# A four-layer graph kernel: one vector addition behind both low parts, softmax's subtraction on another engine, the last layer's third weights split and held still

## Chip, core and metric

One core of one Trainium2 chip runs the whole program in one launch. The metric is device time in microseconds, the median of several executions; each profile is one execution of its own.

## What is computed

`x` holds 64 graphs of 128 nodes with 128 features; `adj` is one 128x128 adjacency for all. Four layers follow each other, each ending in a residual and a normalisation over the features:

```python
x = _layernorm(x + L0(x, adj))          # two products with adj, then four LSTMs over windows of nodes
x = _layernorm(x + L1(x, adj))          # aggregation, W1, batch norm, relu, W2, batch norm
x = _layernorm(x + L2(x, adj, src, dst))  # attention over 256 edges
x = _layernorm(x + L3(x, adj, adj))     # three products with weights and with adj*adj

# L2, on the 256 edges
e = einsum(leaky_relu(Q[src] + K[dst]), a) + log(adj[src, dst] + 1e-8)
ex = exp(e - segment_max(e)[src]); attn = ex / segment_sum(ex)[src]
Y = segment_sum(attn * V[dst]); return Y @ W_out.T

# L3
h = relu((adj*adj) @ (x @ W1)); h = relu((adj*adj) @ (h @ W2)); return (adj*adj) @ (h @ W3)
```

W1 is 128x256, W2 256x512 and W3 512x128 in the last layer.

## The kernel before

The 64 graphs are worked in 16 groups of four, so a tile is 128 partitions by 512 columns (GN). Every stage is a software pipeline in slots: an engine's program for slot i holds the steps of several groups, each so many groups behind. Engines follow their own lists in order and meet at semaphores only, so the order written by hand is the order of the work. SyncE only loads and stores. Where more precision than a single pass is wanted and the data can be kept split, an operand is held as a high part (written by ScalarE from PSUM, `take_hi`, L124) and a low part (VectorE: PSUM minus high, `take_lo`, L127 to L131), and a product is `mm3`: high by high, high by low, low by high (L110 to L112). An unsplit fp32 product is issued as two instructions.

**Last steps of layer 1, first half (`l1_first`).** For group k: TensorE aggregates (`mm_each`, L118), ScalarE copies the result (L955), TensorE multiplies by W1 (L948), ScalarE adds a bias (L976, "kept"), VectorE takes statistics. Ahead of it VectorE adds the residual (L983), takes each graph's statistics (L988, L871), and GpSimd the inverse root. The normalisation of a group is done by ScalarE (L961, groups 0 to 10, after VectorE's small `shift`, L995) or by VectorE (L1011, groups 11 to 15). In ScalarE's slot 12 stands the logarithm of the edges' adjacency (L979), with an activation table of its own.

**Attention, first half (`l2_l3`, slots 0 to 18).** For group i ScalarE scales layer 1's output (`z`, L1316), TensorE transposes it back (L1254), VectorE adds it to x (L1419) and takes statistics (L1409, and `gather_rows`, L871), GpSimd makes the inverse root (L879, L881) and normalises (L1191, L1194); groups 1 and 3 are normalised by ScalarE (L1336), group 0 by VectorE. Three slots later TensorE transposes the group (L1239); ScalarE and VectorE split it (`d_xt`); one slot later TensorE makes queries and values into banks 2 and 3 (`mm3`, L110 to L112, operand `late`), which ScalarE copies (V, then q) and VectorE subtracts from (V, then q, L131). The banks are free for the next slot's product when both low parts are there. The edge scores follow (L1229, L1230, L1327, L1275). In VectorE's slot the order is: low part of V, `gather_rows`, low part of q.

**Softmax**, twice (for eight groups each), is laid over the slots: slot SOFT VectorE scans the maximum forwards, the next slot backwards (L1377), GpSimd subtracts it (L1205), ScalarE takes the exponential in the slot after (L1346), VectorE scans the sum and takes the reciprocal (L1388), GpSimd multiplies (L1209), TensorE transposes (L1300). SOFT is slot 14 and slot 22.

**Attention, second half (slots 19 to 36).** For group j TensorE gathers the values (L1268, L1269), VectorE weighs them (L1401), TensorE sums per node (L1292), ScalarE copies (L1351), TensorE multiplies by the output weights (L118), VectorE adds (L1452). Two groups later ScalarE normalises (L1358).

**Last layer (`l3`, from slot 37 on).** TensorE's step s of a group: (0) aggregate x, (1) W1, (2) aggregate, (3) W2 in four parts, (4) W3, "last" the third aggregation. The order in a slot, for all engines, is

```python
BEHIND = (0, 0, 0, 1, 1)
ORDER = [(0, 0), (3, 0), LAST, (3, 1), (1, 0), (1, 1), (3, 2), (3, 3), (2, 0), (2, 1), NEXT, (4, 0)]
...
            for b, ob in enumerate(group4(o)):
                c = slice(b * 128, (b + 1) * 128)
                for t in range(4):
                    last = nc.tensor.matmul(ob, h2[:, t, c], whole(m, "L3W3", t), start=t == 0, stop=t == 3)
```

Step (4), L1548, is an unsplit product with the data as the held operand. Steps 0, 2 and 4 leave split results (ScalarE L124, VectorE L131); steps 1 and 3 leave one fp32 tile (ScalarE, L1585). After LAST VectorE adds (L838) and takes statistics (L842, L871), GpSimd the inverse root (L879, L881), and one slot later (NEXT) VectorE writes the result (L1599), which SyncE stores.

Of the kernel before, what the change touches and what calls it, by code (L numbers as in the profile page):

```python
# [883 lines left out]
def l1_first(nc, m, ctx, at, cells, gate_act, h_hi, H_done):  # L884
# [29 lines left out]
    ON_ACT = 11  # L914
# [15 lines left out]
    def tensor(pe, k):  # L930
        if k < NG:
            if k < ON_ACT:
                pe.wait_ge(normed_a, k + 1)
            else:
                pe.wait_ge(normed_v, k + 1 - ON_ACT)
# [21 lines left out]
    def norm_a(act, g):  # L957
        act.wait_ge(shifted, g + 1)
# [39 lines left out]
    def vector(v, k):  # L998
# [7 lines left out]
        if ON_ACT <= k + 2 < NG:  # L1006
            n = k + 2
# [7 lines left out]
        if r.AHEAD <= g - 1 < ON_ACT:  # L1015
            shift(v, g - 1)
# [97 lines left out]
def l2_l3(nc, m, out):  # L1114

    with ExitStack() as ctx:
# [5 lines left out]

        V = sb("V", [128, 2, NG, GB, D], F32R)
# [15 lines left out]
        guard = sb("d_guard", [128, 1])  # L1140
        X = m.X[:, :, :].rearrange("p (g b) d -> p g (b d)", b=GB)
# [7 lines left out]
        rooted0, inverse0, normed_v = [sem(f"d_{n}") for n in ("rooted0", "inverse0", "normed_v")]  # L1149
# [13 lines left out]
        l3_tensor, l3_scalar, l3_vector, l3_gpsimd, l3_sync, L3_DEPTH = l3(nc, m, ctx, out, added2)  # L1163
        L3 = FIRST + NG + 2
        SLOTS = L3 + NG + L3_DEPTH
# [10 lines left out]
        with nc.Block() as block:  # L1176
# [5 lines left out]
            def _(pool):  # L1182
# [35 lines left out]
            def _(pe):  # L1218
                def slot(i, parity):
# [51 lines left out]
                    if live(i, 6):  # L1271
# [5 lines left out]
                        last.then_inc(scored, 1)  # L1277
                    if live(j, 2):
# [30 lines left out]
            def _(act):  # L1309
                def slot(i, parity):  # L1310
# [7 lines left out]
                    if i == 1:  # L1318
# [3 lines left out]
                        nc.scalar.activation(mv[:, 0:GB, 1], mv[:, 0:GB, 1], ACT.Sqrt, bias=guard[:, 0:1]).then_inc(rooted0, 1)  # L1322
                    if live(i, 6):
# [23 lines left out]
                    if live(j, 1):  # L1347
# [17 lines left out]
            def _(v):  # L1365
                def softmax(k, step):
# [45 lines left out]
                def slot(i, parity):  # L1412
                    u = (parity + 1) % 2
                    j = i - FIRST
                    if i >= L3:
# [65 lines left out]
def l3(nc, m, ctx, out, out_read):  # L1481
# [5 lines left out]
    def sem(name):  # L1487
        return ctx.enter_context(nc.semaphore(name))

    ax, h1, a1, h2, s3, res = over_pre2(nc, [  # L1490
        ("f_ax", [128, 2, GN], F32R), ("f_h1", [128, 2, GN], F32), ("f_a1", [128, 2, 2, GN], F32R),
        ("f_h2", [128, 4, GN], F32), ("f_s3", [128, 2, GN], F32R), ("f_res", [128, 2, GN], F32)])
    stats = sb("f_stats", [128, B, 6])
    mv = sb("f_mv", [128, B, 2])
    power = sb("f_power", [128, GB])
    X = m.X[:, :, :].rearrange("p (g b) d -> p g (b d)", b=GB)
# [4 lines left out]
    prod, hi, lo = [[sem(f"f_{n}{s}") for s in range(5)] for n in ("prod", "hi", "lo")]  # L1501
# [5 lines left out]
    BEHIND = (0, 0, 0, 1, 1)  # L1507
    PARTS = (1, 2, 2, 4, 1)

    RELU = (False, True, False, True, False)  # L1510
    BANK = ((0,), (1, 2), (3, 1), (4, 5, 6, 7), (5,))
    LAST_BANK = 3
# [154 lines left out]
```

## Time and profile before

| | |
|---|---|
| median of 3 executions | 801.12 us (800.83 to 802.17) |
| the profiled execution's own time | 800.9 us |
| its span in the profile | 799.2 us |
| TensorE, busy share of the span | 93% |
| VectorE | 67% |
| ScalarE | 58% |
| GpSimd | 26% |
| layer 0 and its LSTMs, layer 1's first residuals beside them | up to about 326 us |
| layer 1 | to 414 us |
| attention, first and second half | 414 to 497, to 563 us |
| last layer | 563 to 799 us |

The span runs from the first to the last instruction on the chip; 1.7 us of the execution's time lie around it. A timeline row reads: start, duration, engine, line, operation, out<-in, shape and count; in brackets, the engine's idle time ahead of it and what ended that. Neighbouring instructions of one line are merged, so a duration can be that of several. Matmuls are pipelined: the distance between two starts tells more than a duration.

### The profile page before, as it was taken

What the parts mean: (1) busy time and instruction counts of PE and PEld (TensorE: products, weight loads), DVE (VectorE), ACT (ScalarE), POOL (GpSimd) and SP (SyncE); (2) the same over time, 40 slices, a digit from 0 to 9 for tenths busy, and PEclk for the clock granted to TensorE, in tenths of its full rate; (3) what the DMA queues carried; (4) which work ended last, traced back from release to release, by engine and by line L of the source; (5) the groups of instructions that cost most, each with busy time, mean ns of one, the idle gap of its engine ahead of it and who ended that gap; (6) DMA issues with size and microseconds to landing.
All of it is one profiled execution on the core that took longest, in us unless ns stands there. A gap on an engine that the chain in (4) does not pass through costs nothing. (4 is left out here: it accounts for less than half of the span.)

```text
span 799.2 us, 12375 instructions
## 1 busy us (share of the span) xinstructions
PE 745.6 (93%) x4589; PEld 635.2 (79%) x4589; DVE 532.8 (67%) x1384; ACT 463.2 (58%) x819; POOL 209.4 (26%) x262
## 2 busy tenths in 40 slices
PE   6999999999999999996967998999799999999995
PEld 6899978899998878653426776888799999999894
DVE  3899766767777698998576887798334443434344
ACT  1766677667766657785856776356644444344441
POOL 3344422121110052861004774133101001010101
PEclk9999999999999999999886999999999999999998
DMA  5211080000000000000000000000000000000001
GB/s 166 89 60 59 14 239 2 0 1 1 1 1 1 1 0 2 1 0 1 0 0 1 2 1 1 1 2 0 2 1 14 14 27 14 27 14 27 14 27 40
DMA packets 16779, 17.40 MB, mean 22 GB/s; under 512 B 1616, under 2 KB 11472, under 8 KB 16720
## 3 DMA queue, kind: packets, MB, share of 16 engines
q1 hardware_dynamic: 16720, 16.61, 7.0%
q8 instruction: 37, 0.61, 0.3%
q14 instruction: 22, 0.18, 0.1%
HBM read 12.41 MB, written 4.19 MB: 21 GB/s over the span
## 5 line engine op out<-in xcount | busy, mean ns | idle before, releaser
L758 ACT ACTIVATE gates<-ps,lbias 128x512 f32<-128x512 f32 (+1 forms) x252 | 147.7, 637 | 14.7 <-PE ps L112 11.2
L368 POOL TENSOR_TENSOR H<-hf,H 128x512 fp32r<-128x512 f32 (+1 forms) x36 | 50.1, 1393 | 177.8 <-DVE H L538 177.8
L110 PE MATMUL ps<-H,lstm 128*128 128x512 f32 (+1 forms) x252 | 94.3, 374 | 0.5 <-ACT gates L758 0.5
L1585 ACT ACTIVATE f_h<-ps 128x512 f32<-128x512 f32 x96 | 57.5, 599 | 64.0 <-PE ps L112 61.0
L112 PE MATMUL ps<-H,lstm 128*128 128x512 f32 (+1 forms) x252 | 92.7, 368 | 0.0
L111 PE MATMUL ps<-H,lstm 128*128 128x512 f32 (+1 forms) x252 | 92.6, 368 | 0.0
L749 ACT ACTIVATE tanc<-cell 128x512 f32<-128x512 f32 (+1 forms) x72 | 41.9, 582 | 67.8 <-DVE cell L601 56.7
L131 DVE TENSOR_TENSOR f_a<-ps,f_a 128x512 fp32r<-128x512 f32 x32 | 22.1, 692 | 84.1 <-ACT f_a L124 84.1
L532 DVE TENSOR_TENSOR hf<-gates,tanc 128x512 f32<-128x512 f32 (+1 forms) x72 | 47.7, 663 | 38.5 <-ACT tanc L749 28.5
L1548 PE MATMUL ps<-whole,f_h 128*128 128x128 f32 x512 | 59.9, 275 | 0.7 <-ACT f_h L1585 0.7
L1548 PEld LDWEIGHTS ps<-whole,f_h 128*128 128x128 f32 x512 | 58.5, 192 | 1.1 <-ACT f_h L1585 1.1
L879 POOL TENSOR_SCALAR f_mv<-f_mv 128x4 f32<-128x4 f32 x16 | 3.7, 231 | 207.0 <-DVE f_mv L871 207.0
L110 PE MATMUL ps<-hs,lstm 128*128 128x512 f32 (+1 forms) x144 | 52.0, 361 | 2.6 <-DVE hs L541 2.6
L110 PEld LDWEIGHTS ps<-H,lstm 128*128 128x128 f32 x252 | 47.5, 189 | 7.6 <-POOL H L368 0.9
L112 PEld LDWEIGHTS ps<-H,lstm 128*128 128x128 f32 x252 | 47.4, 188 | 7.7
L111 PEld LDWEIGHTS ps<-H,lstm 128*128 128x128 f32 x252 | 47.5, 189 | 6.7
L110 PE MATMUL ps<-f_a,late 128*128 128x512 f32 x128 | 51.3, 401 | 0.5 <-DVE f_a L131 0.5
L112 PE MATMUL ps<-hs,lstm 128*128 128x512 f32 (+1 forms) x144 | 51.4, 357 | 0.0
L111 PE MATMUL ps<-hs,lstm 128*128 128x512 f32 (+1 forms) x144 | 51.4, 357 | 0.0
L112 PE MATMUL ps<-f_a,late 128*128 128x512 f32 x128 | 50.5, 395 | 0.0
L111 PE MATMUL ps<-f_a,late 128*128 128x512 f32 x128 | 50.1, 391 | 0.0
L124 ACT ACTIVATE f_s<-ps 128x512 fp32r<-128x512 f32 x16 | 9.6, 597 | 48.6 <-PE ps L1548 48.6
(230 smaller groups left out, 1866.2 us busy)
## 6 DMA issues: line engine op xcount, KB each, us to landing
fc<-in_xt SPq DMA_DIRECT2D x16, 256.0 KB, 2.7
out<-f_res SPq DMA_DIRECT2D x32, 128.0 KB, 1.9
lraw<-in_lstm_w SPq DMA_DIRECT2D x8, 256.0 KB, 2.9
late_raw<-in_late_w SPq DMA_DIRECT2D x8, 96.0 KB, 3.1
whole<-in_whole_w SPq DMA_DIRECT2D x1, 576.0 KB, 3.7
gnn<-in_gnn_w SPq DMA_DIRECT2D x1, 192.0 KB, 2.4
row_i<-in_src SPq DMA_DIRECT2D x1, 128.0 KB, 3.2
bg0b<-in_bg SPq DMA_DIRECT2D x1, 64.0 KB, 3.0
```

The lines of the kernel that those rows point to most:

```text
L110: nc.tensor.matmul(out, wh, xh, start=start, stop=False)
L111: nc.tensor.matmul(out, wh, xl, start=False, stop=False)
L112: return nc.tensor.matmul(out, wl, xh, start=False, stop=stop)
L124: return nc.scalar.activation(out, psum, func)
L131: return nc.vector.tensor_tensor(out, psum, f32(hi), ALU.subtract)
L368: nc.gpsimd.tensor_tensor(lo_, cols(c, hf[:, c.q, 0:c.n]), f32(hi_), ALU.subtract).then_inc(H_done, 1)
L532: vec.tensor_tensor(hf[:, q, 0:c.n], gates[:, q, 3, 0:c.n], tanc[:, q, 0:c.n], ALU.mult).then_inc(h_raw, 1)
L749: nc.scalar.activation(tanc[:, c.q, 0:c.n], cell[:, c.q, 0:c.n], ACT.Tanh).then_inc(tanh_done, 1)
L758: nc.scalar.activation(gates[:, c.q, g, 0:c.n], ps[:, 4 * c.q + g, 0:c.n], ACT.Tanh if g == 2 else ACT.Sigmoid, bias=m.lbias[:, col:col + ...
L879: nc.gpsimd.tensor_scalar(var, var, EPS_NORM, None, ALU.add).then_inc(guarded, 1)
L1548: last = nc.tensor.matmul(ob, h2[:, t, c], whole(m, "L3W3", t), start=t == 0, stop=t == 3)
L1585: nc.scalar.activation(BUF[s][:, k, :], ps[:, BANK[s][k], :], ACT.Relu).then_inc(hi[s], 1)
```

## The change

Seven edits go together. In layer 1 ScalarE normalises groups 12 and 14 too. In attention's first half `gather_rows` stands behind both low parts. Softmax's subtraction of the maximum goes from GpSimd to VectorE, right behind the backward scan. An exponential of one column stands in ScalarE's slot 1, behind the square root. The last layer's first product, with its split, stands one slot earlier, into bank 7. Step 3 leaves split results (so VectorE takes four low parts more), W3 is split once in VectorE's slot 33 and is the held operand of step 4, whose result therefore comes out transposed: a new fp32 copy `t3` and a new step 5 of four transposes set it right. The last group's inverse root is taken by ScalarE and VectorE, with an early square root of one column.

```diff
-    ON_ACT = 11
+    ON_ACT = tuple(range(11)) + (12, 14)
...
     def norm_a(act, g):
-        act.wait_ge(shifted, g + 1)
+        act.wait_ge(shifted, len([n for n in ON_ACT if n <= g]))
...
-        if r.AHEAD <= k + 3 and k + 2 < ON_ACT:
+        if r.AHEAD <= k + 3 and k + 2 in ON_ACT:
             norm_a(act, k + 2)
...
-        if r.AHEAD <= g - 1 < ON_ACT:
+        if r.AHEAD <= g - 1 and g - 1 in ON_ACT:
             shift(v, g - 1)
...
-                        if i == SOFT[k] + 1:
-
-                            pool.wait_ge(soft, 5 * k + 3)
-                            nc.gpsimd.tensor_tensor(se[:, k, :], se[:, k, :], top[:, :], ALU.subtract).then_inc(lowered, 1)
...
+                    if i == L3 - 1:
+                        pe.wait_ge(attended, 2)
+                        l3_first[0](pe)
...
+                        nc.scalar.activation(early[:, :], guard[:, :], ACT.Exp).then_inc(early_exp, 1)
...
+                    if i == L3 - 1:
+                        l3_first[1](act)
...
+                        v.wait_ge(soft, 5 * k + 3)
+                        nc.vector.tensor_tensor(e, e, top[:, :], ALU.subtract).then_inc(lowered, 1)
...
+                    if live(i, 4):
+                        take_lo(nc, q[:, parity, LO, :, :], qvp[:, :, Q_, :], q[:, parity, HI, :, :]).then_inc(qvlo, 1)
                     if live(i, 1):
                         gather_rows(nc, v, mv, stats, i - 1, counted, gathered)
-                    if live(i, 4):
-                        take_lo(nc, q[:, parity, LO, :, :], qvp[:, :, Q_, :], q[:, parity, HI, :, :]).then_inc(qvlo, 1)
...
+                    if i == SPLIT:
+                        w = whole(m, "L3W3", 0, 4 * 128)
+                        nc.vector.tensor_copy(w3[:, HI, :], w).then_inc(split, 1)
+                        v.wait_ge(split, 1)
+                        nc.vector.tensor_tensor(w3[:, LO, :], w, f32(w3[:, HI, :]), ALU.subtract).then_inc(split, 1)
...
-    BEHIND = (0, 0, 0, 1, 1)
+    BEHIND = (0, 0, 0, 1, 1, 2)
...
+    RELU = (False, True, False, True, False, False)
+
+    WHOLE_F32 = (False, True, False, False, True, False)
+    BANK = ((0,), (1, 2), (3, 1), (4, 5, 6, 7), (5,), (3,))
...
-    ORDER = [(0, 0), (3, 0), LAST, (3, 1), (1, 0), (1, 1), (3, 2), (3, 3), (2, 0), (2, 1), NEXT, (4, 0)]
+    ORDER = [(0, 0), (3, 0), (5, 0), (3, 1), (1, 0), (1, 1), LAST, (3, 2), (3, 3), (2, 0), (2, 1), NEXT, (4, 0)]
...
+        elif s == 4:
+            for t in range(4):
+                c = slice(t * 128, (t + 1) * 128)
+                last = mm3(nc, o, w3[:, HI, c], w3[:, LO, c], h2[:, HI, t, :], h2[:, LO, t, :], t == 0, t == 3)
         else:
-            for b, ob in enumerate(group4(o)):
-                c = slice(b * 128, (b + 1) * 128)
-                for t in range(4):
-                    last = nc.tensor.matmul(ob, h2[:, t, c], whole(m, "L3W3", t), start=t == 0, stop=t == 3)
+            for ob, x in zip(group4(o), group4(t3)):
+                last = nc.tensor.transpose(ob, x, m.ident[:, :])
...
+        if i == NG + 1:
+            var = mv[:, (NG - 1) * GB:NG * GB, 1]
+            act.wait_ge(made, 2)
+            nc.scalar.activation(early[:, :], guard[:, :], ACT.Sqrt).then_inc(early_root, 1)
+            act.wait_ge(gathered, NG)
+            nc.scalar.activation(var, var, ACT.Sqrt, bias=guard[:, 0:1]).then_inc(rooted, 1)
...
+                        v.wait_ge(rooted, 1)
+                        nc.vector.reciprocal(var, var).then_inc(inverse, 1)
+                        v.wait_ge(inverse, 1)
```

## Rows read from the trace of the kernel before

**Rows 1.** Chain that ended last, the last layer: start, length, engine, output, line, count.

```profile
664.44 3.57 PE ps L1548 x32
...
676.50 1.78 PE ps L1538 x16
678.29 3.57 PE ps L1548 x32
```

**Rows 2.** Timeline of one slot of the last layer, TensorE and VectorE.

```profile
671.03 0.69 DVE L838 TENSOR_TENSOR X<-ps,X 128x512 f32<-128x512 f32 x1 [0.77 <-PE ps L112]
...
672.67 0.38 DVE L871 BATCH_NORM_AGGREGATE f_mv<-f_stats 128x2 f32<-128x6 f32 x4
...
673.59 0.39 PE L110 MATMUL ps<-f_a,late 128*128 128x512 f32 x1
...
676.34 0.49 PE L1538 MATMUL ps<-adj,f_h 128*128 128x128 f32 x3
```

**Rows 3.** Timeline of attention's first half, slots 6 to 10, four engines.

```profile
455.13 0.36 PE L110 MATMUL ps<-late,d_xt 128*128 128x256 f32 x1 [0.27 <-DVE d_q L131]
...
457.95 0.69 DVE L131 TENSOR_TENSOR V<-ps,V 128x512 fp32r<-128x512 f32 x1 [0.47 <-ACT d_q L124]
...
458.56 0.37 DVE L871 BATCH_NORM_AGGREGATE d_mv<-d_stats 128x2 f32<-128x6 f32 x4
...
458.85 0.66 DVE L131 TENSOR_TENSOR d_q<-ps,d_q 128x512 fp32r<-128x512 f32 x1
...
459.02 0.23 POOL L879 TENSOR_SCALAR d_mv<-d_mv 128x4 f32<-128x4 f32 x1 [1.03 <-DVE d_mv L871]
...
459.65 0.36 PE L110 MATMUL ps<-late,d_xt 128*128 128x256 f32 x1 [0.27 <-DVE d_q L131]
...
461.47 1.04 POOL L1194 TENSOR_TENSOR X<-X,d_mv 128x512 f32<-128x512 f32 x1
```

**Rows 4.** Timeline of slots 16 and 17, around the first softmax.

```profile
485.09 0.69 DVE L131 TENSOR_TENSOR V<-ps,V 128x512 fp32r<-128x512 f32 x1 [0.30 <-ACT d_q L124]
...
487.10 0.63 PE L1239 MATMUL ps<-ident,X 128*128 128x128 f32 x4 [1.46 <-issue]
...
487.69 0.28 PE L111 MATMUL ps<-late,d_xt 128*128 128x256 f32 x1
```

**Rows 5.** Timeline of layer 1's last groups: ScalarE, VectorE, TensorE.

```profile
363.46 1.28 ACT L979 ACT_TABLE_LOAD   x1
...
364.57 0.38 DVE L871 BATCH_NORM_AGGREGATE c_mv<-c_stats 128x2 f32<-128x6 f32 x4
...
365.17 0.58 ACT L955 ACTIVATE c_agg<-ps 128x512 f32<-128x512 f32 x1
...
368.19 1.88 PE L948 MATMUL ps<-c_agg,whole 128*128 128x512 f32 x4
```

**Rows 6.** Timeline of the end: step 4 of the last group, its last product, its result.

```profile
785.99 3.84 PE L1548 MATMUL ps<-whole,f_h 128*128 128x128 f32 x32 [0.69 <-ACT f_h L1585]
...
791.24 0.50 PE L110 MATMUL ps<-f_s,adj2s 128*128 128x512 f32 x1 [1.41 <-DVE f_s L131]
...
795.74 1.11 DVE L1599 TENSOR_SCALAR f_res<-X,f_mv 128x128 f32<-128x128 f32 x4 [0.48 <-POOL f_mv L881]
```

**Rows 7.** Timeline of the last layer's first steps, ScalarE and TensorE.

```profile
562.19 3.17 ACT L1358 ACTIVATE X<-X,e_below,mv 128x128 f32<-128x128 f32 x8
...
566.62 0.38 PE L110 MATMUL ps<-late,f_ax 128*128 128x256 f32 x1 [2.22 <-DVE f_ax L131]
```

**Rows 8.** Timeline of attention's first slots.

```profile
419.63 1.12 PE L1254 MATMUL ps<-ident,d_z 128*128 128x128 f32 x4 [1.24 <-ACT d_z L1316]
...
434.25 0.57 ACT L124 ACTIVATE V<-ps 128x512 fp32r<-128x512 f32 x1
```

**Rows 9.** Timeline of attention's second half, group 14.

```profile
553.25 0.68 DVE L1401 TENSOR_TENSOR e_av<-ps,attn 128x512 f32<-128x512 f32 x1
...
556.08 1.95 PE L1292 MATMUL ps<-srce,e_av 128*128 128x128 f32 x16
```

More of the change, by code:

```diff
@@ L931, in tensor @@
         if k < NG:
-            if k < ON_ACT:
-                pe.wait_ge(normed_a, k + 1)
+            on_act = len([g for g in ON_ACT if g <= k])
+            if k in ON_ACT:
+                pe.wait_ge(normed_a, on_act)
             else:
-                pe.wait_ge(normed_v, k + 1 - ON_ACT)
+                pe.wait_ge(normed_v, k + 1 - on_act)
             pe.wait_ge(gate_act, gates_all if k else gates_all - 4)
@@ L1005, in vector @@
             add(v, g)
-        if ON_ACT <= k + 2 < NG:
-            n = k + 2
+        n = k + 2
+        if ON_ACT[-2] - 1 <= n < NG and n not in ON_ACT:
             v.wait_ge(ready, n + 1)
@@ L1140, in l2_l3 @@
         guard = sb("d_guard", [128, 1])
+        early = sb("d_early", [128, 1])
         X = m.X[:, :, :].rearrange("p (g b) d -> p g (b d)", b=GB)
@@ L1147, in l2_l3 @@
         SUM_BANK, OUT_BANK = 6, 5
-        rooted0, inverse0, normed_v = [sem(f"d_{n}") for n in ("rooted0", "inverse0", "normed_v")]
+        rooted0, inverse0, normed_v, early_exp = [sem(f"d_{n}") for n in ("rooted0", "inverse0", "normed_v", "early_exp")]
         made, scaled, back, added, counted, gathered, guarded, ready, centred, normed, lowered_a, normed_a = [
@@ L1161, in l2_l3 @@
         SOFT = (NG // 2 + 6, NG + 6)
-        l3_tensor, l3_scalar, l3_vector, l3_gpsimd, l3_sync, L3_DEPTH = l3(nc, m, ctx, out, added2)
+        w3, l3_first, l3_tensor, l3_scalar, l3_vector, l3_gpsimd, l3_sync, L3_DEPTH = l3(nc, m, ctx, over_V, out, added2)
         L3 = FIRST + NG + 2
+        SPLIT = FIRST + NG // 2 + 6
+        split = sem("f_split")
         SLOTS = L3 + NG + L3_DEPTH
@@ L1495, in l3 @@
     power = sb("f_power", [128, GB])
+    guard = sb("f_guard", [128, 1])
+    early = sb("f_early", [128, 1])
+    rooted, inverse, early_root = [sem(f"f_{n}") for n in ("rooted", "inverse", "early_root")]
     X = m.X[:, :, :].rearrange("p (g b) d -> p g (b d)", b=GB)
@@ L1543, in product, with first_product, first_hi, first_lo @@
                            a1[:, HI, t, :], a1[:, LO, t, :], t == 0, t == 1)
-        else:
-            for b, ob in enumerate(group4(o)):
-                c = slice(b * 128, (b + 1) * 128)
-                for t in range(4):
-                    last = nc.tensor.matmul(ob, h2[:, t, c], whole(m, "L3W3", t), start=t == 0, stop=t == 3)
-        return last
+        elif s == 4:
+            for t in range(4):
+                c = slice(t * 128, (t + 1) * 128)
+                last = mm3(nc, o, w3[:, HI, c], w3[:, LO, c], h2[:, HI, t, :], h2[:, LO, t, :], t == 0, t == 3)
+        else:
+            for ob, x in zip(group4(o), group4(t3)):
+                last = nc.tensor.transpose(ob, x, m.ident[:, :])
+        return last
+    def first_product(pe):
+        pe.wait_ge(m.normed, 1)
+        product(0, 0, 0).then_inc(prod[0], 1)
+    def first_hi(act):
+        act.wait_ge(prod[0], 1)
+        take_hi(nc, pair(0, 0)[HI], bank(0, 0, 0)).then_inc(hi[0], 1)
+    def first_lo(v):
+        v.wait_ge(hi[0], 1)
+        h_, l_ = pair(0, 0)
+        take_lo(nc, l_, bank(0, 0, 0), h_).then_inc(lo[0], 1)
     def tensor(pe, i):
         for what in ORDER:
-            if what == NEXT:
+            if what == NEXT or (what, i) == ((0, 0), 0):
                 continue
@@ L1567, in tensor @@
             elif k == 0:
-                pe.wait_ge((hi if RELU[s - 1] else lo)[s - 1], count(s - 1, PARTS[s - 1] - 1, g))
+                pe.wait_ge((hi if WHOLE_F32[s - 1] else lo)[s - 1], count(s - 1, PARTS[s - 1] - 1, g))
             if (s, k) == (2, 0):
@@ L1579, in scalar @@
         for what in ORDER:
-            if what in (NEXT, LAST) or not live(i, BEHIND[what[0]]):
+            if what in (NEXT, LAST) or (what, i) == ((0, 0), 0) or not live(i, BEHIND[what[0]]):
                 continue
@@ L1583, in scalar @@
             act.wait_ge(prod[s], count(s, k, i - BEHIND[s]))
-            if RELU[s]:
-                nc.scalar.activation(BUF[s][:, k, :], ps[:, BANK[s][k], :], ACT.Relu).then_inc(hi[s], 1)
-            else:
-                take_hi(nc, pair(s, k)[HI], ps[:, BANK[s][k], :]).then_inc(hi[s], 1)
+            func = ACT.Relu if RELU[s] else ACT.Copy
+            if WHOLE_F32[s]:
+                nc.scalar.activation(single(s, k), ps[:, BANK[s][k], :], func).then_inc(hi[s], 1)
+            else:
+                take_hi(nc, pair(s, k)[HI], ps[:, BANK[s][k], :], func).then_inc(hi[s], 1)
+        if i == NG + 1:
[4 more added lines that the diff above has]
+            nc.scalar.activation(var, var, ACT.Sqrt, bias=guard[:, 0:1]).then_inc(rooted, 1)
     def vector(v, i):
@@ L1593, in vector @@
                     g = i - 3
-                    v.wait_ge(ready, g + 1)
+                    if g < NG - 1:
+                        v.wait_ge(ready, g + 1)
+                    else:
+                        var = mv[:, g * GB:(g + 1) * GB, 1]
+                        v.wait_ge(rooted, 1)
+                        nc.vector.reciprocal(var, var).then_inc(inverse, 1)
+                        v.wait_ge(inverse, 1)
                     wait(v, stored[g % 2], 32 * (g // 2))
@@ L1606, in vector @@
                     gather_rows(nc, v, mv, stats, i - 2, counted, gathered)
-            elif live(i, BEHIND[what[0]]) and not RELU[what[0]]:
+            elif live(i, BEHIND[what[0]]) and not WHOLE_F32[what[0]] and (what, i) != ((0, 0), 0):
                 s, k = what
@@ L1610, in vector @@
                 h_, l_ = pair(s, k)
-                take_lo(nc, l_, ps[:, BANK[s][k], :], h_).then_inc(lo[s], 1)
+                take_lo(nc, l_, ps[:, BANK[s][k], :], h_, relu=RELU[s]).then_inc(lo[s], 1)
     def gpsimd(pool, i):
         if i == 0:
+            nc.gpsimd.memset(guard[:, :], EPS_NORM).then_inc(made, 1)
             nc.gpsimd.memset(power[:, :], -0.5).then_inc(made, 1)
-            pool.wait_ge(made, 1)
-        if live(i, 2):
+            pool.wait_ge(made, 2)
+        if live(i, 2) and i - 2 < NG - 1:
             root_rows(nc, pool, mv, power, i - 2, gathered, guarded, ready)
```

31 lines of the change are left out of this document (19 added, 12 removed).

## The prediction

> **What bounds the kernel now.** I read the page for the stages, then the chain of waits, then the timeline of each stage that the change touches. In the last layer the chain consists of TensorE's products alone and one slot lasts 678.29 - 664.44 = 13.85 us, of which step 4 takes 3.57 [rows 1]. VectorE waits for TensorE there [rows 2]. In attention's first half a slot lasts 459.65 - 455.13 = 4.52 and goes round a loop of three engines: product, ScalarE's copies, V's low part 2.82 after the product's start, `gather_rows`, q's low part, next product; TensorE stands still for 0.27 in it [rows 3]. Around the first softmax TensorE waits 1.46 more, for a group that GpSimd normalised late because the subtraction stood in front of it in its queue [rows 4]. At layer 1's end TensorE, ScalarE and VectorE pass work round closely [rows 5].
>
> **The last layer, step by step.** Removed: 3.57 per group. Added: twelve passes of 128x512, which the same form shows as 676.34 - 673.59 = 2.75 [rows 2], and four transposes. Four transposes and the first pass behind them take 487.69 - 487.10 = 0.59 [rows 4]; less that pass (half the columns of one of the twelve, so 0.12) they cost 0.47, with 0.63, the busy time shown, as the upper end. Net gain 3.57 - 2.75 - 0.47 = 0.35 per group, at the other end 0.19.
>
> Is TensorE still the bound? VectorE takes four more low parts (0.69 each, as in [rows 3]) on a slot of 13.5 in which it waits today. The tight place is step 4's wait for the low part of step 3's last quarter. Copy and low part behind a product stop TensorE for 1.41 by the mark; counted from 785.99 + 3.57, the distance of starts, for 1.68 [rows 6]; in between stand the two parts of step 2, 1.78 [rows 1]. So it fits with 0.1 to spare, provided that VectorE is free: LAST's addition and statistics keep it from 671.03 to 673.05, 2.0 us [rows 2], and the last quarter's copy ends 3.5 after LAST does (2.75 for two quarters, the rest for the copy). The third aggregation now waits for a copy (under the 1.38 of a quarter of step 3, half of 2.75), then has a quarter and step 1 (another 1.4) as cover for copy and low part. The first products of the next slot cover step 4's own copy. PSUM banks are read before each is written again by these same waits.
>
> Sum up to the last group: fifteen step-4 products, 15 x (3.57 - 2.75) = 12.3 gained, and fourteen sets of transposes, 14 x 0.47 = 6.6 paid: -5.7. **The last group** loses. Step 2 isn't there to cover the low part: today step 4 waits 0.69, now 1.4 (+0.7). Step 4 with its drain goes from 3.84 to 2.9 (-0.9). Then the copy to `t3` (0.69, like the wait in front of step 4) and transposes with drain (0.6) stand in front of the same 1.41 [rows 6] (+1.3), and the previous group's transposes with a short wait for its low part add 0.5. Together +1.6. **The last root** goes from GpSimd to ScalarE: the final write starts at 795.74 after a wait of 0.48 [rows 6]; it can't gain more, because the group before is being written until then, and it pays a reciprocal, some 0.2: -0.3. The early square root and its table lie under the last product. **The first product early**: ScalarE's eight normalisations last 3.17 from 562.19, the split comes behind them and TensorE waits 2.22 [rows 7]. Now the copy stands behind the first four, 1.6 sooner, but the second four then stand ahead of step 1's first copy; TensorE starts at about 565.2 instead of 566.62, and the following copies just keep up: -1.5. VectorE's residual of group 15 is pushed back 1.6, and nobody needs it before the next slot. Last layer: -5.7 + 1.6 - 0.3 - 1.5 = -5.9.
>
> **Layer 1: a wait is added.** ScalarE's normalisation of group 14 stands in its slot 12 and needs VectorE's `shift` of that group, the last instruction of VectorE's slot 11, behind the statistics of group 15. Those end at 364.95 today [rows 5]; without the normalisation of group 12 (four tiles, 1.1, as the last of [rows 6]) they end 0.85 sooner, shift at 364.1. ScalarE has been idle since about 362. Queued behind it: the normalisation 1.6, the two bias copies 1.2, then the logarithm with its table load. The load, at 363.46 today, starts at 364.15 + 1.6 + 1.2 = 367.0. The aggregation's copy follows it by 365.17 - 363.46 = 1.71: at 368.7, done at 369.3. TensorE needs that copy for the product that starts at 368.19 today [rows 5]. So the product starts at 369.35 and everything behind it moves: +1.2. VectorE's relief, 2 x 1.1 at most, lies beside that. Bounds: -2.2 and +1.7.
>
> That load bears on a rule. From its start to the copy's start 1.71 pass, the logarithm included [rows 5]. The Trainium skill, ScalarE: Activation LUTs, What ACT_TABLE_LOAD costs, gives a switch of table 1.28 us and a drain of 1.38 besides. The load agrees with the page; the drain isn't seen here in front of the next work. By the page each of the two loads on the path would hold ScalarE for 1.4 longer, and the sum below would be -3.2.
>
> **Attention's start.** The early exponential brings the load (1.28) and a one-column activation (some 0.1 to 0.2) into ScalarE's slot 1, ahead of the next `z`, for which TensorE waits already, 1.24 [rows 8]. No cover: +1.4, between 1.3 and 1.5. In slot 5 `gather_rows` now comes 0.58 later (one low part), and the root behind it goes into group 3's normalisation on ScalarE, which V's copy at 434.25 [rows 8] has to wait for. Some of it is slack: I take +0.45 of 0 to 0.6.
>
> **Slots 6 to 14.** From V's low part to q's 0.90 pass; without `gather_rows` it is 458.56 - 457.95 = 0.61. The loop is then 2.82 + 0.61 + 0.80 = 4.23 [rows 3], and TensorE's idle 0.27 sets about the same limit. GpSimd: from the gather's end its root and two passes take 461.47 + 1.04 - 458.93 = 3.58, and the result is due two slots on. Counted from the product's start: gather ends at 3.80 + 0.58 = 4.38, result at 7.96, with hand-over and transposes the product can start at 8.45: two slots of 4.23. It fits with nothing to spare. Nine slots by 0.27: -2.4, between -2.6 and 0.
>
> **Softmax.** GpSimd's subtraction leaves and VectorE takes 256 columns, with its wait some 0.45 (between 0.35, half of a 512-column low part, and 0.7). In slot 15 VectorE's idle is 0.30 [rows 4]: +0.2. GpSimd starts the root of group 14 a microsecond sooner, so the transposes at 487.10 no longer wait; the product behind them, at 487.5, is then ready at 485.09 + 0.61 + 0.80 = 486.5: -1.0. It takes the table load's absence to hold this, since the exponential would sit before the copies. The second softmax: VectorE is full there, so between 0 and +0.5; GpSimd's pass on the same tiles no longer disturbs it, taken as 0.
>
> **The split of W3**, two operations of at most 0.69, stands ahead of the weighing of group 14. That ends at 553.93 and its product starts at 556.08 [rows 9]: 2.1 of cover for 1.4. Nothing; without the cover 1.4.
>
> Attention: 1.4 + 0.45 - 2.4 + 0.2 - 1.0 = -1.35. **Sum**: 1.2 - 1.35 - 5.9 = -6.05 against the profiled execution's 800.9 (span 799.2 and 1.7 around it): 794.9. The median shown lies 0.2 above that execution, so **795.1**.
>
> **Rivals.** *Low parts late (slower).* Place: step 4's wait for the last low part, in each of fifteen slots. If VectorE finishes it x later than I count, the slot grows by x - 0.1; from x = 0.5 the 6.05 are gone. It happens if VectorE takes the last-but-one quarter's low part only after GpSimd's root (0.23 + 1.04 behind the statistics), 1.3 late, and both low parts follow: the wait then is about 0.5 a slot, +7.5: 802.6. For it: more than half of VectorE's new work falls between LAST and step 4. Against: its subtractions from PSUM run at 0.69 beside GpSimd's passes today [rows 3]. Chance 0.06.
> *Attention gives nothing back.* GpSimd's result misses two shortened slots, or the slower clock of the first slots lasts longer with TensorE idle for 1.4 more: the 2.4 and 1.0 go: 798.5. For: no spare in the loop. Against: both counts close. 0.15.
> *Layer 1 is relieved.* If ScalarE's wait were hidden, VectorE's saving shows, 1 to 2 us in place of +1.2: 792.5. Against: in-order queues leave little doubt of who waits. 0.12.
> *The switch costs its drain.* Each of the two loads then holds ScalarE for 1.4 longer on the path: 797.9. Against: 1.71 in [rows 5]. 0.04. This is what the page named above, ScalarE: Activation LUTs of the Trainium skill, would have.
> *The early parts don't do what they say* (transposes at 0.63, the first product held up by its copy): 15 x 0.16 + 1.5: 799.0. 0.05.
> The forecast keeps 0.58; its own range is 793.5 to 797.
>
> A difference under 0.2%, 1.6 us, can't be told from no change. Faster 0.92, same 0.03, slower 0.05. The range for 8 in 10 takes in layer 1's relief and most of attention's failure: 792.3 to 798.2.
>
> **What would show it.** Last layer: slots of 13.5, TensorE without idle in front of step 4 save in the last group; an idle in front of each would mean the low parts are late. Layer 1: ScalarE idle for 2 us ahead of the normalisation of group 14, and the last product 1.2 later. Attention: the load ahead of the third `z`; slots of 4.25 from slot 6; no 1.46 at the transposes. Wrong it is if slots of the last layer stay at 13.85 or layer 1 ends sooner.

## The result, and the profile after

The changed kernel takes 797.36 us, the median of 5 executions (795.88 to 797.96), against 800.92 us of the kernel before (800.77 to 802.17, 5 executions beside them). The ratio is 0.995, with a 95% interval of 0.9936 to 0.9964. So it is faster by 3.6 us, where the forecast had 6.0; 797.4 lies inside the range, near its upper end. The profiled execution took 797.16 us (span 795.4), 3.74 less than that of before.

Busy time, from the page after: VectorE has gone from 67% to 72%, TensorE stays at 93%.

```profile
PE 741.2 (93%) x4333; PEld 620.2 (78%) x4333; DVE 575.1 (72%) x1447; ACT 475.4 (60%) x847; POOL 208.1 (26%) x259
```

Where the 3.74 come from is read by setting the same instruction of both timelines side by side, stage by stage, and noting where the distance between them changes. Against [rows 5]: timeline of layer 1's last groups after, ScalarE and TensorE.

```profile
366.81 1.28 ACT L980 ACT_TABLE_LOAD   x1
368.11 0.51 ACT L980 ACTIVATE loga<-loga,eps_log 128x256 f32<-128x256 f32 x1
368.52 0.58 ACT L956 ACTIVATE c_agg<-ps 128x512 f32<-128x512 f32 x1
369.15 2.52 PE L949 MATMUL ps<-c_agg,whole 128*128 128x512 f32 x4 [2.29 <-ACT c_agg L956]
...
371.46 1.91 PE L118 MATMUL ps<-ahat,X 128*128 128x128 f32 x8
```

The wait is the forecast's: the load starts at 366.81 instead of 363.46, the product at 369.15 instead of 368.19, +0.96. But the four products behind the wait then last 2.52 instead of 1.88, and the eight of the next aggregation 1.91, where the one ahead of the wait (365.70) took 1.16. The granted clock says why. Windows behind the wait (after the window: its length, busy time by engine, then PEclk):

```profile
370.00:380.00 10.00, 7.12 (x19) 3.70 (x17) 6.37 (x11) 5.36 (x9) 0.07 (x1) 0.83 0.00 0
380.00:395.00 15.00, 12.40 (x23) 5.33 (x24) 6.28 (x12) 11.26 (x16) 0.63 (x1) 0.77 0.00 1
```

Before, these windows show 0.88 and 0.85. The granted clock falls to its lower level (1.2 of 2.4 GHz) in both kernels, but here twice: from 370.5 to 373.9, which is new, and from 380.7 to 387.5, in the idle of 5.47 between layer 1's two halves, which has its counterpart before at 377.6 to 384.4 (idle of 5.48). Three windows, the first two of the changed kernel, the third of the kernel before:

```profile
371.00:373.00 2.00, 2.00 (x9) 1.53 (x8) 1.27 (x2) 1.01 (x2) 0.00 (x0) 0.50 0.00 0
381.00:387.00 6.00, 4.40 (x5) 1.85 (x6) 0.76 (x3) 3.51 (x5) 0.00 (x0) 0.50 0.00 1
```

```profile
378.00:384.00 6.00, 4.12 (x5) 1.85 (x6) 0.72 (x4) 3.23 (x5) 0.00 (x0) 0.50 0.01 1
```

Attention begins at 417.18 instead of 414.45: +2.73 in all, of which 0.96 is the wait.

Against [rows 8]: attention's start. The load stands ahead of the third `z`, as foreseen:

```profile
421.47 1.28 ACT L1328 ACT_TABLE_LOAD   x1
...
423.72 1.11 PE L1255 MATMUL ps<-ident,d_z 128*128 128x128 f32 x4 [2.76 <-ACT d_z L1320]
...
433.47 0.69 DVE L131 TENSOR_TENSOR V<-ps,V 128x512 fp32r<-128x512 f32 x1 [1.34 <-ACT d_q L124]
```

The third transposition is 4.09 later than before (+1.36 in this part), V's first low part, at 429.85 before, 3.62 (+0.89), the second 4.02 (+0.40 more). Against [rows 3]: V's low parts, three slots on end.

```profile
452.13 0.69 DVE L131 TENSOR_TENSOR V<-ps,V 128x512 fp32r<-128x512 f32 x1 [0.21 <-ACT d_q L124]
...
456.39 0.69 DVE L131 TENSOR_TENSOR V<-ps,V 128x512 fp32r<-128x512 f32 x1 [0.20 <-ACT d_q L124]
...
460.65 0.69 DVE L131 TENSOR_TENSOR V<-ps,V 128x512 fp32r<-128x512 f32 x1 [0.20 <-ACT d_q L124]
```

A slot lasts 4.26, and TensorE is busy for the whole of the windows 450 to 470: it is now the bound itself. From the second low part to that of slot 17 (491.11, before 490.33) 3.24 are gained. The second softmax costs 0.28 (VectorE's subtraction of 0.43). Against [rows 7] and [rows 6]: the last layer's first steps and its end.

```profile
566.14 0.39 PE L110 MATMUL ps<-late,f_ax 128*128 128x256 f32 x1 [1.58 <-DVE f_ax L131]
...
781.35 0.50 PE L110 MATMUL ps<-f_h,f_w 128*128 128x512 f32 x1 [1.41 <-DVE f_h L130]
...
785.11 0.66 PE L1580 MATMUL ps<-ident,f_t 128*128 128x128 f32 x4 [0.69 <-ACT f_t L1631]
...
787.18 0.79 PE L110 MATMUL ps<-f_s,adj2s 128*128 128x512 f32 x1 [1.41 <-DVE f_s L131]
...
792.00 1.11 DVE L1657 TENSOR_SCALAR f_res<-X,f_mv 128x128 f32<-128x128 f32 x4
```

Step 1 starts 0.48 earlier although this layer begins 1.06 late (ScalarE's first normalisation of [rows 7] starts at 563.25): 1.5 gained. Between them lie the slots; VectorE's addition behind LAST comes every 13.51:

```profile
603.44 0.69 DVE L838 TENSOR_TENSOR X<-ps,X 128x512 f32<-128x512 f32 x1 [0.77 <-PE ps L112]
...
616.95 0.69 DVE L838 TENSOR_TENSOR X<-ps,X 128x512 f32<-128x512 f32 x1 [0.76 <-PE ps L112]
```

No row of TensorE between 603 and 622 has an idle: the four new low parts cost it nothing. At the end step 4 waits 1.41 as forecast, but the last product's first row lasts 0.79 instead of 0.50 [rows 6]: the lower clock again, 4.82 from its start to the final write where 4.15 are seen at full clock. Sum, in this execution: -0.2 before layer 1's end, +2.9 in layer 1, +1.3 at attention's start, -3.2 in slots 6 to 17, +0.3 at the second softmax, -1.5 at the first product, -4.8 for fourteen slots, +1.2 up to the last product and +0.3 behind it: -3.7.

### The profile page after: what moved, and what is told of

Read it like the earlier page. It is cut to its first block and busy times, and to the rows that moved or that the text cites. A ratio compares the mean times of both kernels' runs of the same rounds, so it can differ in the third digit from the quotient of the medians.

```text
span 795.4 us, 11952 instructions
## 1 busy us (share of the span) xinstructions
PE 741.2 (93%) x4333; PEld 620.2 (78%) x4333; DVE 575.1 (72%) x1447; ACT 475.4 (60%) x847; POOL 208.1 (26%) x259
## 5 line engine op out<-in xcount | busy, mean ns | idle before, releaser
L124 ACT ACTIVATE f_h<-ps 128x512 fp32r<-128x512 f32 x64 | 38.3, 599 | 58.6 <-PE ps L112 58.6
L130 DVE SCALAR_TENSOR_TENSOR f_h<-ps,f_h 128x512 fp32r<-128x512 f32 x64 | 44.3, 692 | 33.0 <-ACT f_h L124 33.0
L131 DVE TENSOR_TENSOR f_ax<-ps,f_ax 128x512 fp32r<-128x512 f32 x16 | 11.1, 692 | 34.4 <-ACT f_ax L124 34.4
L118 PEld LDWEIGHTS ps<-gnn,gates 128*128 128x128 f32 x256 | 32.0, 196 | 4.4 <-DVE gates L351 3.0
L1110 PE MATMUL ps<-c_hid,whole 128*128 128x512 f32 x64 | 30.3, 636 | 5.5 <-ACT c_hid L1072 5.5
```

Source lines behind the costliest of these rows:

```text
L118: last = nc.tensor.matmul(o, x, w, start=True, stop=True)
L124: return nc.scalar.activation(out, psum, func)
L130: return nc.vector.scalar_tensor_tensor(out=out, in0=psum, scalar=0.0, in1=f32(hi), op0=ALU.max, op1=ALU.subtract)
L1110: last = nc.tensor.matmul(ps[:, i % 2, :], whole(m, "L1W2", t), hid[:, i % 2, t, :], start=t == 0, stop=t == 1)
```

## The experiments

My theory after the comparison: all mechanisms are as predicted, and layer 1's wait costs more than itself because TensorE's clock falls behind it. The rivals: the clock is low there for another reason; or the table load, not the wait for group 14, is what is paid. The kernel before was run again beside every set, each set on a chip of its own: 801.26, 801.61 and 802.04 us. Kernels of different sets are compared by their ratio to it, and by the traces. The changed kernel itself has 0.995 in one set and 0.9933 in another (`after_again`), on the average 0.9941, and nearly the same median in both; so between sets I give a difference both by ratios against 0.9941 and by medians against 797.4, and hold neither to better than 1 us. The traces too differ where the code doesn't: layer 1's aggregation of group 10, ahead of every edit, starts between 351.05 and 352.82 us in the 14 profiles. So in traces I compare distances between two instructions.

### Layer 1: four kernels

`no_layer1`, the part undone:

```diff
-    ON_ACT = tuple(range(11)) + (12, 14)
+    ON_ACT = tuple(range(11))
```

> Layer 1 undone alone: groups 11 to 15 are normalised by VectorE as in the kernel before, all else as in the changed kernel (797.4 us). In the trace of the changed kernel layer 1 ends 2.73 us late: 0.96 by the wait of ScalarE for group 14, the rest by products at a lower granted clock behind TensorE's idle of 2.29. Theory (both come from this part): 2.7 less, 794.6, attention starts at 414.4 and TensorE's clock at 370 to 395 us is back at 0.85 and more. Rival (the lower clock has another cause and stays): 1.0 less, 796.4.

Measured: 795.28 us, ratio 0.9927 (0.9913 to 0.994). That is 2.1 under the changed kernel by medians, 1.1 by ratios; in the profiled executions the distance from aggregation 11 to attention's start is 2.8 shorter, and TensorE's clock over 370 to 395 us is 0.86 on average (0.96 and 0.80 in the two windows above), as in the kernel before (0.86), against 0.79 in the changed one. So the trace has the theory's 2.7, while the times lie between it and the rival's 1.0. `after_again`, below, says why.

`ln_late`, the logarithm behind the last bias copies:

```diff
-        if k == NG - 4:
+        if k == r.SLOTS - 1:
             nc.scalar.activation(m.loga[:, :], m.loga[:, :], ACT.Ln, bias=m.eps_log[:, 0:1]).then_inc(logged, 1)
```

> The logarithm and its table load stand at the end of layer 1's first part, behind the last bias copies, instead of in slot 12; all else as in the changed kernel (797.4 us). Theory: ScalarE's copy that the late product waits for starts at 366.81 instead of 368.52, the product at 367.4 instead of 369.15, TensorE's idle in front of it is 0.6 instead of 2.3, so its clock stays up: 1.7 + 1.5 = 3.2 less, 794.2. Rival (the wait for group 14, not the load, is what lowers the clock): 1.7 less, 795.7. Second rival (VectorE's last statistics set the end of the part): under 1 less, 796.5.

Measured: 793.87 us, ratio 0.9909 (0.9895 to 0.9922), 3.5 under the changed kernel by medians, 2.6 by ratios: the theory, or nearly. TensorE's wait ahead of that product is 0.47, and from the aggregation of group 13 to attention 50.53 pass instead of 54.41; some 0.4 of that is the later fall of the clock, which lasts 3.4 us in this profile and 6.8 in the others. The load was exposed only because it stood behind the late normalisation.

`shift_early`, VectorE's shift of group 14 ahead of the statistics of group 15:

```diff
+        if g - 1 == ON_ACT[-1]:
+            shift(v, g - 1)
         if g < NG:
             count(v, g)
-        if r.AHEAD <= g - 1 and g - 1 in ON_ACT:
+        if r.AHEAD <= g - 1 and g - 1 in ON_ACT[:-1]:
             shift(v, g - 1)
```

> VectorE makes the shift of group 14 ahead of the statistics of group 15 instead of behind them; all else as in the changed kernel (797.4 us). The root of group 14 is there at 361.4, VectorE is free for it at 362.6 instead of 363.8, so ScalarE's normalisation starts 1.15 earlier (idle 1.1 instead of 2.2) and the late product at 368.0 instead of 369.15, behind an idle of 1.15 instead of 2.29. Theory: 1.15 less, and of the 1.5 that the lower clock costs a part between nothing and all: 795.5, between 794.7 and 796.3. Rival (something else holds ScalarE): no difference, 797.4.

Measured: 794.87 us, ratio 0.9922 (0.9909 to 0.9934), 2.5 under by medians and 1.5 by ratios. Timeline of TensorE:

```profile
368.69 1.98 PE L949 MATMUL ps<-c_agg,whole 128*128 128x512 f32 x4 [1.44 <-ACT c_agg L956]
370.51 1.05 PE L118 MATMUL ps<-ahat,X 128*128 128x128 f32 x8
```

Behind an idle of 1.44 the products run at full speed (1.98 and 1.05, against 2.52 and 1.91). By the trace 2.73 are gained from aggregation 13 to attention: 1.2 up to the late product, the rest behind it, where the clock stays at 1.00 until 379.0.

`shift_ln`, both moves:

> The two moves together: shift of group 14 ahead of the statistics of group 15, logarithm and its load behind the last bias copies. Theory: ScalarE's copy is ready at about 365.7, TensorE does not wait for it and its clock stays up; the end of layer 1 comes 1.2 + 1.7 + 1.5 = 4.4 earlier at most, as far as VectorE's statistics let it: 793.3, between 792.9 and 794.2. Rival (beyond the first 2.7, the chain is VectorE's and the second move adds nothing to either alone): 794.6.

Measured: 792.72 us (792.14 to 795.07), ratio 0.9899 (0.9885 to 0.9913), 4.6 under by medians and 3.4 by ratios. TensorE doesn't wait there any more, and from aggregation 13 to attention 49.86 pass. The moves add, so the chain isn't VectorE's. VectorE's relief shows too, now that nothing waits: from aggregation 11 to attention 56.99 pass, 1.6 less than in the kernel before (58.59). The profile is that of its slowest execution (795.07); the clock falls in it once more at 438.3, and attention's slots 6 and 7 take 5.25 and 4.54. The kernels whose names begin with sl, below, start from this one.

### The same kernel again

`after_again` has no edit.

> The changed kernel itself, beside the kernels of this call. 797.4 and a ratio of 0.995 again, if the time of its layer 1 does not depend on the chip; with TensorE's clock kept up behind the idle of 2.29 it would be 795.9.

Measured: 797.25 us, ratio 0.9933 (0.9916 to 0.995), six executions from 794.38 to 797.76; the profiled one is that of 794.38. Its timeline of the place:

```profile
369.24 1.98 PE L949 MATMUL ps<-c_agg,whole 128*128 128x512 f32 x4 [2.29 <-ACT c_agg L956]
371.06 1.05 PE L118 MATMUL ps<-ahat,X 128*128 128x128 f32 x8
```

The same kernel, the same idle of 2.29, and this time the clock stays up until 377.9, about where it falls in the kernel before; attention begins at 415.59 instead of 417.18. So the fall is not a fixed price of the wait. It comes in some executions and not in others, and the changed kernel's executions spread over 2.1 and 3.4 us in the two sets. The mean granted clock of the six goes with their times: 0.984 and 0.983 for the two short ones (794.38 and 795.27), 0.978 or 0.979 for the four of 797.2 to 797.8. Where the fall stays away, `no_layer1` gains the wait alone, which fits its ratio. Of the two numbers that I had put down, most of the six executions lie near 797.4, the profiled one lies 1.5 below the other (795.9): it also got its clock back sooner at attention's start.

### Attention: three kernels on shift_ln

`sl_no_exp` leaves out the early exponential:

```diff
-                        nc.scalar.activation(early[:, :], guard[:, :], ACT.Exp).then_inc(early_exp, 1)
```

> Base: the changed kernel with both moves in layer 1 (shift_ln, 792.7). The early exponential is left out, so its table is loaded at the first softmax again. Theory: attention's start gains the load's 1.36 at the third z, some 0.9 to 1.3 of it at slot 5; in slot 16 ScalarE loads the table ahead of its copies and TensorE's wait there comes back, 0.3 to 1.3: 792.7, between 791.9 and 793.5. Rival (the load in slot 16 is hidden): 791.5.

Measured: 792.83 us, ratio 0.9886 (0.9871 to 0.9901), against 0.9899 of its base: no difference. The table load is back in slot 16, and the transposition that waited 1.46 in [rows 4] waits 0.77, as in the changed kernel (0.76, at 487.90). Timeline of that slot:

```profile
482.13 1.28 ACT L1352 ACT_TABLE_LOAD   x1
483.42 0.42 ACT L1352 ACTIVATE se<-se 128x256 f32<-128x256 f32 x1
...
483.46 0.63 PE L1242 MATMUL ps<-ident,X 128*128 128x128 f32 x4 [0.77 <-issue]
```

Over slots 6 to 19 the load costs 0.2 (60.50 against 60.34). My prediction had the gain of 1.0 there hang on its absence; that is wrong. What it saves at the start depends on the clock: from attention's start to V's first low part it is 15.35 here; kernels with the early exponential show 15.10 (`after_again`, `sl_soft_back`), 15.11 (`sl_no_first`), 16.29 (the changed kernel), 16.51 (`shift_early`), 16.54 (`no_layer1`), 16.67 (`sl_gather_back`) and 16.68 (`shift_ln`, `ln_late`). Without it, the kernel before and `l3_only` show 15.40. The third transposition comes 1.36 later in the changed kernel and 1.52 later in the other seven; what differs besides is when the granted clock comes back from 0.50.

`sl_z_ahead` makes the third `z` ahead of group 0's root:

```diff
-                    if live(i, 0):
-
-                        wait(act, back, i - 1)
-                        nc.scalar.activation(z[:, parity, :], pre2[:, i, :], ACT.Identity, bias=m.bn2[:, 1:2],
+                    for n in ((), (1, 2))[i == 1] if 1 <= i <= 2 else (i,):
+                        if not live(n, 0):
+                            continue
+                        wait(act, back, n - 1)
+                        nc.scalar.activation(z[:, n % 2, :], pre2[:, n, :], ACT.Identity, bias=m.bn2[:, 1:2],
```

> Base: shift_ln (792.7). ScalarE makes the third z ahead of group 0's root and the early exponential instead of behind them; in the trace of the changed kernel it stands idle for 2.45 there, waiting for group 0's statistics, while the z's own buffer is free. Theory: the table load then lies beside work that does not wait for ScalarE; the third transposition comes 2.0 earlier and V's low part of slot 4 some 1.2 to 1.7: 791.2, between 790.8 and 791.8. Rival (group 1's statistics and root on VectorE and GpSimd set the start): 792.4.

Measured: 792.6 us (790.97 to 792.67), ratio 0.9879 (0.9863 to 0.9895): the lowest of the study, 4.3 under the changed kernel of the same set by ratios. In the trace 15.26 pass to V's first low part: 1.4 less than in `shift_ln`'s profile, but no less than in `after_again`. The times don't separate it from its base (its ratio's interval overlaps); by these profiles the 1.4 of the theory shows only against one in which the clock comes back late.

`sl_gather_back` puts `gather_rows` between the two low parts again:

```diff
                     if live(i, 4):
-                        take_lo(nc, q[:, parity, LO, :, :], qvp[:, :, Q_, :], q[:, parity, HI, :, :]).then_inc(qvlo, 1)
                     if live(i, 1):
                         gather_rows(nc, v, mv, stats, i - 1, counted, gathered)
+                    if live(i, 4):
+                        take_lo(nc, q[:, parity, LO, :, :], qvp[:, :, Q_, :], q[:, parity, HI, :, :]).then_inc(qvlo, 1)
```

> Base: shift_ln (792.7). The gathering of attention's statistics goes back between the two low parts. Theory (this order is what shortens slots 6 to 14): slots of 4.52 instead of 4.26, nine by 0.26 = 2.4 more, slot 5 0.4 less: 794.7; the transposes at the softmax stay without their wait. Rival (the slots are short because GpSimd no longer subtracts or the table is there, not by the order): 792.3.

Measured: 795.0 us (793.64 to 796.6), ratio 0.9914 (0.9898 to 0.9929): 1.2 above its base by the ratios, whose intervals overlap, 2.3 by the medians; against `sl_no_exp` of the same set, 2.2. The slots are 4.52 again (4.26 in the changed kernel), and slot 5 is 5.50 instead of 5.89. TensorE shows 9.47 busy of 10.00 where the changed kernel shows 10.00. Window of the same stretch:

```profile
460.00:470.00 10.00, 9.47 (x81) 7.71 (x80) 8.19 (x30) 7.18 (x12) 6.89 (x9) 1.00 0.01 2
```

From V's second low part to slot 17 there pass 55.34, against 51.76 in the changed kernel: 2.5 for the slots, and 1.05 because the clock falls once more at 437.8, in slot 6. The order of the low parts is what shortens the slots.

### The softmax's subtraction, the first product, the last layer alone

`sl_soft_back` gives the subtraction back to GpSimd, in the slot in which VectorE had it:

```diff
+                        if i == SOFT[k] + 1:
+
+                            pool.wait_ge(soft, 5 * k + 3)
+                            nc.gpsimd.tensor_tensor(se[:, k, :], se[:, k, :], top[:, :], ALU.subtract).then_inc(lowered, 1)
...
-                        v.wait_ge(soft, 5 * k + 3)
-                        nc.vector.tensor_tensor(e, e, top[:, :], ALU.subtract).then_inc(lowered, 1)
```

> Base: shift_ln (792.7, at its best 792.1). The softmax's subtraction goes back to GpSimd. Theory: at the first softmax TensorE waits again for the group that GpSimd normalises late, 0.8 more, and VectorE's 0.28 at the second softmax come back: 793.2. Rival (with slots of 4.26 GpSimd has no spare, and two transpositions are late instead of one): 794.5. Second rival (the early table alone took that wait away): 792.4.

Measured: 793.78 us, ratio 0.9893 (0.988 to 0.9907). In the trace one slot is 5.32 instead of 4.46, with the transposition's wait back:

```profile
484.77 0.63 PE L1246 MATMUL ps<-ident,X 128*128 128x128 f32 x4 [1.54 <-issue]
```

Over the slots it costs 0.8, and the second half is 0.25 shorter: a net 0.6 by the trace, which the ratios can't tell from nothing. Late is one transposition, not two, and the early table, still in place, does not prevent it.

`sl_no_first` puts the last layer's first product back into its own slot, into bank 0:

```diff
-                    if i == L3 - 1:
-                        pe.wait_ge(attended, 2)
-                        l3_first[0](pe)
...
-                    if i == L3 - 1:
-                        l3_first[1](act)
...
-                    if i == L3 - 1:
-                        l3_first[2](v)
```

> Base: shift_ln (792.7). The last layer's first product stands in its own slot again, behind attention. Theory: its copy waits for ScalarE's eight normalisations again and step 1 starts 1.5 later: 794.2. Rival (the early copy only moves the second four normalisations onto the path): 793.0.

Measured: 796.18 us (794.3 to 796.69), ratio 0.9921 (0.9906 to 0.9935), so 1.8 above its base by the ratios, whose intervals overlap, 3.5 by the medians, and 2.4 above `sl_soft_back` of the same set. Up to step 1 the trace shows the 1.5 of the theory, with the old wait; then the clock falls here too:

```profile
563.51 0.39 PE L110 MATMUL ps<-late,f_ax 128*128 128x256 f32 x1 [2.22 <-DVE f_ax L131]
...
566.45 3.78 PE L1563 MATMUL ps<-adj,f_h 128*128 128x128 f32 x16 [0.69 <-ACT f_h L1626]
```

The kernel before has the same 2.22 at this place [rows 7], and step 2's sixteen products behind it lasted 2.05 there. From there to the first addition behind LAST this kernel loses 2.3 more.

`l3_only` undoes layer 1's part, the early exponential, the gathering's order and the subtraction's place together, with the four diffs above.

> The last layer's part alone, with the split of W3 and its first product early: layer 1, the early exponential, the order of the gathering and the softmax's subtraction are as in the kernel before. By the prediction's terms 5.9 less than before; by the two traces 4.9 less, since the last group loses 1.4 and more instead of 0.5 to 1.1. Theory: 796.4 against 801.3 of the kernel before, slots of 13.5. Rival (the slots are short only with attention's part, or the last product's clock is higher here): 795.4.

Measured: 796.27 us, ratio 0.9928 (0.9916 to 0.9941), so 5.8 under its kernel before, between 4.7 and 6.7: nearer the rival of that text than my theory of 4.9, but the interval holds both. The trace decides. From the low part of slot 19 to the final write the trace shows 291.34 against 296.83: -5.5. The reason is the one that the rival named, the last product at full clock. The 4.9 were read from one execution in which it was not.

### Keeping TensorE busy

`z_warm` adds products that nobody reads to `sl_z_ahead`:

```diff
+                keep_warm(nc, m, 7)
+
+
+def keep_warm(nc, m, n):
+    w = whole(m, "L1W2", 0)
+    for k in range(n):
+        for o in group4(m.ps[:, 6, :]):
+            nc.tensor.matmul(o, w, w, start=True, stop=True)
...
+                    if i < 6:
+                        keep_warm(nc, m, (1, 1, 1, 0, 2, 0)[i])
```

> Base: sl_z_ahead (792.6), where TensorE runs at half its clock from 415 to about 427 us, behind 5.2 us in which it stands still before attention. Added: products that nobody reads, four of 128x128 each time, into a PSUM bank that is free: seven such sets behind the last product of layer 1's second half, one each in attention's slots 0, 1 and 2, two in slot 4. Theory (the clock falls because TensorE stands still; kept busy it stays): the granted clock at 415 to 430 us is well over 0.5, the twelve passes of the first V and q take 1.5 instead of 2.7, V's low part of slot 4 comes 2 us earlier: 790.6. Rival (the clock does not follow this, or is taken away elsewhere): 792.6. Second rival (the added products are in the way): 793.5.

Measured: 792.28 us, ratio 0.9881 (0.9865 to 0.9897): no faster than its base. Yet the clock did what the theory says. Window of attention's first slots in `z_warm`, then the same window in `sl_z_ahead`:

```profile
420.00:425.00 5.00, 3.28 (x27) 2.74 (x25) 4.55 (x24) 3.39 (x8) 1.30 (x3) 1.00 0.00 0
```

```profile
420.00:425.00 5.00, 2.57 (x13) 1.82 (x11) 3.85 (x18) 3.22 (x7) 2.46 (x4) 0.50 0.00 0
```

From attention's start to V's first low part 13.36 pass instead of 15.26: 1.9 gained. It is paid back at the door. Timeline at the passage from layer 1:

```profile
408.64 6.41 PE L1122 MATMUL ps<-whole 128*128 128x128 f32 x56
```

```profile
415.33 2.44 ACT L1333 ACTIVATE d_z<-pre,bn 128x512 f32<-128x512 f32 x3 [3.30 <-PEq L1067]
```

and starts 2.72 behind VectorE's last instruction instead of 0.51, 2.2 late. A set takes 0.92. Fewer sets, that end before 412.6, were not tried.

## Why the prediction was partly right

**Right, with their size.** The slot of attention's first half (4.26, forecast 4.23; nine of them and the softmax's first part 3.24 against 3.2), slot 5 (+0.40 against +0.45), the last layer's slot (-0.34 each; forecast -0.35), the wait of 1.41 ahead of the last step 4, the first product early (-1.5), W3's split (nothing), the last root (a reciprocal and no wait of 0.48: -0.35 against -0.3). The rival with late low parts didn't come: TensorE shows no idle in front of step 4 until the last group.

**The term that failed: layer 1, +1.2.** Its mechanism holds: ScalarE waits for group 14's shift, the load is pushed behind it, the product is 0.96 late. The price was wrong, 2.73 to 2.9 in the profiled execution. `no_layer1` gives 1.1 to 2.1 back by the times, `shift_early` shows the products at full speed behind an idle of 1.44, and `after_again` shows that behind the same 2.29 the clock may also stay up: there attention begins 1.14 later than before, the forecast's 1.2. So what failed is that one price was given to a term that has two. I priced a wait on TensorE as its length, and left out what stands behind it at the lower clock. The page that I cite next would have warned me: the Trainium skill, TensorE: Matmul & The Clock Gate, What's actually happening, says that the number of slow matmuls in one and the same kernel varies from run to run. This case agrees (2.52 and 1.98 for the same four products in two executions).

**Sizes.** Attention's start was +0.89 instead of +1.4; this term has no one value, since the slow clock's end moves it between -0.3 and +1.3 (15.10 and 16.68 against 15.40 before). The last group cost 1.2 up to its last product against 0.8 in the forecast's terms (step 4 with its drain takes 3.07 instead of 2.9, the transposes 0.66 instead of 0.6, and the third aggregation of the group before waits 0.19), and the lower clock 0.67 more in 6 of 13 profiles with this last layer; `l3_only`, without that, shows -5.5 against the forecast's -5.9. The second softmax cost 0.28, which I had as 0 with 0.5 as its upper end; in the profile of `no_layer1`, with the same subtraction on VectorE, this 0.28 is missing, so it is not shown to be the subtraction's. The transposes around the first softmax, forecast to wait no longer, still wait 0.76; the gain there came all the same.

**A wrong reason with a right number.** I held that the first softmax's -1.0 needs the early table. `sl_no_exp` keeps it but for 0.2, and `sl_soft_back` loses 0.8 with the early table in place: it is GpSimd's relief alone. The early exponential buys nothing that the runs can show.

**The rivals.** That the table switch costs a drain, which the Trainium skill, ScalarE: Activation LUTs, What ACT_TABLE_LOAD costs, would add, is not borne out: the logarithm starts 1.30 after its load does, the early exponential 1.29, and the logarithm's load starts at 366.81, just as the bias copies end (366.80). That rival's 797.9 lies closest to the measured 797.4 of all, by chance. The others didn't come either: attention gave its 3.2 back, layer 1 didn't end sooner, and the early product gained its 1.5. Why the clock falls behind 2.29 in one execution and not in the next was not settled; the runs show only that it does.

**How far one profile carries.** The changed kernel's first profile lies 3.74 under that of the kernel before, its second one 6.5 (794.38 against 800.9). The forecast of 6.05 lies between them, so a hit or a miss of 2 us in the total is in part the luck of the execution; the terms above, read between two instructions, are firmer.

## What to carry to other kernels

An idle of TensorE costs its length and, in some executions, the products behind it at the lower clock: price both, and look at the windows' granted clock on either side before calling a wait small. When work is moved to an engine in order, look at what already stands behind the new wait; moving that (here the logarithm, and a four-column shift) took off 3.4 to 4.6 us, as much as the whole change had. One profile of a kernel whose executions spread by 3 us is one draw; profile it twice before explaining a term of 1 us.

## What the runs showed that I had not expected

The clock of the same place, in 14 profiles. Layer 1, idle of 2.29: fell once in two. The last layer's first product, idle of 2.22: stayed in the kernel before, fell in `sl_no_first`; with the idle of 1.58 of the early product it stayed in all twelve. The last product, behind idles of 1.41, 0.69 and 1.41: in 6 of 13 the clock had fallen when it began or within 0.1 us, in the other seven it fell 0.8 to 2.8 us later. And in all 14 profiles, that of the kernel before too, it falls in the idle of 5.5 between layer 1's two halves, between 376 and 381 us, for 6.8 us (3.4 in `ln_late`). Products without a reader keep the clock at 1.00 where it was 0.50, but a block's end waits for them.
